# Layer 0's modulation in two halves, the loads of the start in another order, and new places for all stages

## The diff under test

Three things are done. Layer 0's modulation weights are loaded in two halves of 432 columns, and in each of the layers 0, 2 and 3 the steps that follow the product (copy of the split columns `ms`, transposes `mo`, copy and add of one `mv`) are made twice, once for attention's two vectors and once for the MLP's two. At the start, `half`, a tile of constants, has a semaphore of its own, and the second half of the modulation weights, QR's matrix, its helper matrices and the q and k gains are issued in a new step `wz` of the planned order, where they had stood in the fixed list ahead of it. All places of the tables are new numbers.

```diff
-PAIR = {"ln": (0.662, -2.829, 1.449, 1.012, -1.735, 1.64), "xh": (-0.398, -4.451, 2.966, -1.558, 2.058, 3.947),
...
+PAIR = {"ln": (-1.771, -2.252, -1.605, 1.661, -1.935, 3.474), "xh": (-0.19, -4.36, 3.103, -1.855, 2.524, 3.685),
...
-         "piece": -0.651, "wq 0": -13.098, "wf 0": -0.205, "wf step": 0.714, "wq 2": 8.148, "wf 2": -1.922, "wq 3": 0.415,
-         "x": -10.312, "x step": 0.066, "qr early": 1.295}
+         "piece": -0.767, "wq 0": -12.978, "wf 0": -0.65, "wf step": 0.802, "wq 2": 8.398, "wf 2": 0.019, "wq 3": 0.422,
+         "x": -12.235, "x step": 0.161, "qr early": 3.03}
...
-        for k, stage in enumerate(("ms", "mo", "mv")):
-            put(s + 0.2 + 0.05 * k, stage, l)
+        for hf in range(2):
+            for k, stage in enumerate(("ms", "mo", "mv")):
+                put(s + 0.2 + 0.2 * hf + 0.05 * k, stage, l, hf)
...
     def pieces(l, part, s, step):
         first = min(j for j, p in enumerate(PIECES) if p[0] == l and p[1] == part)
-        put(s - 0.3, "pk", l, part)
+        if l == 0 and part == "q":
+            put(s - 0.19, "wz")
+        put(s - 0.3 if l or part == "f" else s - 0.15, "pk", l, part)
         for j in range(first, last_piece(l, part) + 1):
             put(s + step * (j - first) - START["piece"], "wd", j)
...
             for l in (0,):
-                e.dma_start(MODS[l][0][0][:, 0:864], a[f"mod{l}"][0:128]).then_inc(SEM[f"d_mod{l}"], 16)
-                e.dma_start(MODS[l][0][1][:, 0:864], a[f"mod{l}"][128:145]).then_inc(SEM[f"d_mod{l}"], 16)
+                e.dma_start(MODS[l][0][0][:, 0:432], a[f"mod{l}"][0:128, 0:432]).then_inc(SEM[f"d_mod{l}"], 16)
+                e.dma_start(MODS[l][0][1][:, 0:432], a[f"mod{l}"][128:145, 0:432]).then_inc(SEM[f"d_mod{l}"], 16)
             xr = a["x"].rearrange("b t c -> t b c")
             e.dma_start(X[:, 0:G, :], xr[:, 0:G, :]).then_inc(SEM["d_x0"], 16)
-            e.dma_start(half[:], a["half"]).then_inc(SEM["d_small"], 16)
-            e.dma_start(gqk[:], a["gqk"].rearrange("a (h d) -> a h d", d=HD).to_broadcast([128, 32, HD])).then_inc(SEM["d_small"], 16)
-            e.dma_start(T1, a["qr"]).then_inc(SEM["d_qr"], 16)
-            e.dma_start(WY[:], a["wy"].rearrange("p (a b) -> p a b", a=8)).then_inc(SEM["d_qr"], 16)
+            e.dma_start(half[:], a["half"]).then_inc(SEM["d_half"], 16)
             for stage, i in steps["sp"]:
-                if stage == "mw" and i[0]:
+                if stage == "wz":
+                    e.dma_start(MODS[0][0][0][:, 432:864], a["mod0"][0:128, 432:864]).then_inc(SEM["d_modb"], 16)
+                    e.dma_start(MODS[0][0][1][:, 432:864], a["mod0"][128:145, 432:864]).then_inc(SEM["d_modb"], 16)
+                    e.dma_start(T1, a["qr"]).then_inc(SEM["d_qr"], 16)
+                    e.dma_start(WY[:], a["wy"].rearrange("p (a b) -> p a b", a=8)).then_inc(SEM["d_qr"], 16)
+                    e.dma_start(gqk[:], a["gqk"].rearrange("a (h d) -> a h d", d=HD).to_broadcast([128, 32, HD])).then_inc(
+                        SEM["d_small"], 16)
+                elif stage == "mw" and i[0]:
...
             for stage, i in steps["dve"]:
                 if stage == "ms":
-                    l = i[0]
+                    l, hf = i
                     k = LAY.index(l)
                     mr, mrs = MODS[l][1:]
-                    w.wait_ge(*at("mod_cp", k, 1))
+                    w.wait_ge(*at("mod_cp", k, hf))
...
-                    for q, kind in enumerate((SH_A, SC_A, SH_M, SC_M)):
+                    for q in (2 * hf, 2 * hf + 1):
+                        kind = (SH_A, SC_A, SH_M, SC_M)[q]
...
                 elif stage == "mv":
-                    l = i[0]
-                    k = LAY.index(l)
-                    w.wait_ge(*at("mod_t", k))
+                    l, hf = i
+                    k, r = LAY.index(l), slice(2 * hf, 2 * hf + 2)
+                    w.wait_ge(*at("mod_t", k, hf))
...
                 elif stage == "mo":
-                    l = i[0]
+                    l, hf = i
                     k = LAY.index(l)
                     mr, mrs = MODS[l][1:]
                     bk = take(stage, i)
-                    w.wait_ge(*at("mod_cp", k, 1))
-                    w.wait_ge(*at("mod_rs", k))
-                    for q, kind in enumerate((SH_A, SC_A, SH_M, SC_M)):
+                    w.wait_ge(*at("mod_cp", k, hf))
+                    w.wait_ge(*at("mod_rs", k, hf))
+                    for q in range(2):
+                        kind = (SH_A, SC_A, SH_M, SC_M)[2 * hf + q]
```

More of the change, by code:

```diff
@@ L423 @@
[L423 to L434, removed]
-         "piece": -0.651, "wq 0": -13.098, "wf 0": -0.205, "wf step": 0.714, "wq 2": 8.148, "wf 2": -1.922, "wq 3": 0.415,
-         "x": -10.312, "x step": 0.066, "qr early": 1.295}
+PAIR = {"ln": (-1.771, -2.252, -1.605, 1.661, -1.935, 3.474), "xh": (-0.19, -4.36, 3.103, -1.855, 2.524, 3.685),
+        "xt0": (-1.642, -1.808, -0.621, -1.766, -1.025, -0.804), "xe0": (-4.089, -5.261, -1.365, -2.879, -3.229, -9.815),
+        "xt1": (-1.502, -1.685, -0.544, -0.642, -0.907, -0.428), "xe1": (-3.774, -3.598, 0.014, -1.56, -2.841, -9.227),
+        "xs": (-0.437, -1.151, 3.639, 0.816, 1.917, -6.197)}
@@ new lines @@
+TILE = {"qkv": (-1.154, -0.789, 0.091, -1.081, -0.171, -0.716), "v": (-3.647, -0.872, 1.482, 4.661, 3.936, 3.178),
[14 rows of a table added]
+GROUP = {"mln": (-8.063, -3.785, -7.548, -3.774, -9.434, 2.162), "mxh": (-0.999, 2.284, 2.254, 4.807, 0.709, 5.025),
+         "mxt": (0.222, -0.538, -0.457, -7.161, -1.41, -9.129), "mxe": (4.744, 1.524, 0.849, -10.38, 4.496, 7.413),
+         "mxs": (-24.234, -18.281, -8.221, -17.377, -8.856, -24.45), "rt": (1.762, 2.519, -10.792, -20.286, -12.404, -27.89),
+         "bi": (-3.106, -1.96, 6.451, -25.496, 1.635, -21.865)}
@@ new lines @@
+EXPERT = {"up": (1.365, -1.623, -3.817, -4.355, 1.26, 2.538), "ue": (-15.99, -17.09, -9.503, -8.084, -3.405, -10.574),
+          "gm": (-11.449, -9.671, 1.824, 6.987, 0.428, 0.427), "dn": (1.773, 1.633, 5.286, 6.86, 3.735, 3.771),
+          "de": (3.64, 1.977, 6.298, 5.471, 4.424, 13.431)}
+STEP = {"mxt": (1.175, 0.733, 0.887), "up": (0.082, 0.975, 0.078), "dn": (1.852, 2.258, 0.032), "expert": (-6.967, -15.113, 0.9)}
+START = {"layer 2": 4.168, "layer 3": 6.031, "mlp": (2.608, 1.32, 3.889), "mlp last": (-1.214, 2.913, 5.633),
+         "mlp step": (4.104, -1.947, -1.901), "rot": 3.143, "rot step": 0.709, "qr": -0.612, "qr step": 0.381, "e1": -5.687,
+         "e1 step": 0.995, "e2": 12.263, "e3": -4.341, "e5": 1.002, "e6": 2.716, "sq": 7.255, "sq step": 1.436, "q1": 1.657,
+         "q2": -4.941, "switch": 0.404, "lend": -0.362, "mod 0": 0.377, "mod 2": 2.129, "mod 3": 2.667, "gates": -9.464,
+         "piece": -0.767, "wq 0": -12.978, "wf 0": -0.65, "wf step": 0.802, "wq 2": 8.398, "wf 2": 0.019, "wq 3": 0.422,
+         "x": -12.235, "x step": 0.161, "qr early": 3.03}
@@ L578 @@
 SEM = {}
-PER = {"mod_mm": 2, "mod_cp": 2, "rtv": 2, "cc": 2, "qc": 2, "xsh": 2, "mxsh": 2, "xh": 2, "xhp": 2, "mxhp": G, "mxh": G, "mxt": G, "mxe": 2 * G, "bi": 2,
+PER = {"mod_mm": 2, "mod_rs": 2, "mod_t": 2, "mod_tv": 2, "mod_ok": 2, "mod_cp": 2, "rtv": 2, "cc": 2, "qc": 2, "xsh": 2, "mxsh": 2, "xh": 2, "xhp": 2, "mxhp": G, "mxh": G, "mxt": G, "mxe": 2 * G, "bi": 2,
        "dn": 2, "de": 2, "madd": 2, "rxt": G, "rxe_v": G, "rxe_a": G, "rv": 2, "re": 2, "sq": 4, "sqc": 4,
@@ L705, in program @@
                      "d_ga1 d_ga2 d_gm0 d_gm1 xhp mxhp z_h me d_mr0 d_mr1 d_first d_small d_late z_pool ml z_oc d_ot0 d_ot1 d_oc0 "
-                     "d_oc1 d_os0 d_os1 d_rb0 d_rb1 qea qev wyt wya wyd d_sg2 bi bq").split():
+                     "d_oc1 d_os0 d_os1 d_rb0 d_rb1 qea qev wyt wya wyd d_sg2 bi bq d_modb d_half").split():
             SEM[name] = st.enter_context(nc.semaphore("m_" + name))
@@ L765, in over @@
             if stage == "mo":
-                return [at("mod_tv", LAY.index(i[0]))]
+                return [at("mod_tv", LAY.index(i[0]), i[1])]
             if stage == "s1":
@@ L948, in gpsimd_program @@
             e.memset(sc[:], 0.0).then_inc(SEM["z_pool"], 1)
-            w.wait_ge("d_small", 32)
+            w.wait_ge("d_half", 16)
             count = [0]
@@ L1036, in modulate @@
             def modulate(l, f, b, dst1, dst2, bk, s1, v1, s2, v2):
-                w.wait_ge(*at("mod_ok", LAY.index(l)))
+                w.wait_ge(*at("mod_ok", LAY.index(l), f // 2))
                 if l == 0:
@@ L1053, in scalar_program @@
                         w.wait_ge("d_gs2", 16)
-                        w.wait_ge(*at("mod_t", 1))
-                        w.wait_ge(*at("mod_rs", 1))
+                        w.wait_ge(*at("mod_t", 1, 1))
+                        w.wait_ge(*at("mod_rs", 1, 1))
                     e.copy(MODS[l][1][:, 432 * hf:432 * hf + 432], bank["ma", i][0:32, 0:432]).then_inc(SEM["mod_cp"], 1)
@@ L1188, in scalar_program @@
                         w.wait_ge("d_gs3", 16)
-                        w.wait_ge(*at("mod_t", 2))
```

(45 more changed lines are left out.)

## The program it belongs to

```python
def block(x, c, ...):                       # layers 0, 2 and 3 (layer 0 has gains on q and k)
    mod = silu(c) @ w_mod + b_mod           # (32, 6*144)
    sh_a, sc_a, g_a, sh_m, sc_m, g_m = split(mod, 6)
    h = ln(x) * (1 + sc_a) + sh_a           # attention's half of the modulation
    q, k, v = heads(h @ w_qkv + b_qkv)      # 16 heads of 9 channels
    q, k = ln(q) * g_q, ln(k) * g_k         # layer 0 only
    x = x + g_a * (softmax(q @ k.T / 3) @ v @ w_proj + b_proj)
    h = ln(x) * (1 + sc_m) + sh_m           # the MLP's half of the modulation
    x = x + g_m * (gelu(h @ w1 + b1) @ w2 + b2)
    return x                                # layer 3: 4 experts, the 2 best of each token, mixed by gates

def rotation(x, c, P, W, b):                # layer 1
    U = qr(P).Q                             # P is 144 x 64
    R = expm(skew(silu(c) @ W.T + b))       # one 64 x 64 matrix for each sample
    z = x @ U
    return x + (z @ R - z) @ U.T
```

## Where the time went without the edit

| | before |
|---|---|
| time, median of 2 runs | 1340.72 us (1339.63 to 1341.8) |
| the profiled execution's own time | 1343.88 us |
| its span in the profile | 1342.1 us |
| TensorE matmuls, busy | 1249.0 us (93%) |
| VectorE, busy | 927.6 us (69%) |
| ScalarE, busy | 898.7 us (67%) |
| GpSimd, busy | 623.8 us (46%) |
| DMA queue of the loads and stores, share of 16 engines | 19.8% |

### One profiled run, no edit

How to read it: one execution, slowest core, us unless ns; L and a number is a source line. 1 busy time by engine, 2 the same in 40 slices (tenths; PEclk the granted TensorE clock), 3 DMA queues, 4 the chain that set the end, 5 groups by cost and what they waited for, 6 DMA issues and landing times. The chain is left out here.

```text
span 1342.1 us, 35778 instructions
## 1 busy us (share of the span) xinstructions
PE 1249.0 (93%) x13172; PEld 1028.3 (77%) x13172; DVE 927.6 (69%) x2757; ACT 898.7 (67%) x1786; POOL 623.8 (46%) x734
## 2 busy tenths in 40 slices
PE   8999989899889999789999998899999999999998
PEld 6567767677767676677777777778888888888897
DVE  6888888898885565778777766875565656564431
ACT  3765777877766556667766767766777677767542
POOL 5784687877675331123332333435434242523431
PEclk9999999999988899889999988999999999999999
DMA  6331111112111102432222222221120221212100
GB/s 191 83 100 36 44 48 43 47 48 60 40 42 41 57 19 63 121 84 68 63 66 57 63 57 64 64 61 48 32 55 29 55 58 36 51 33 61 47 7 27
DMA packets 98066, 76.11 MB, mean 57 GB/s; under 512 B 25536, under 2 KB 83179, under 8 KB 97766
## 3 DMA queue, kind: packets, MB, share of 16 engines
q1 hardware_dynamic: 97894, 73.83, 19.8%
HBM read 43.27 MB, written 28.95 MB: 54 GB/s over the span
## 5 line engine op out<-in xcount | busy, mean ns | idle before, releaser
L1815 PE MATMUL p_B<-s_pC,s_H 128*128 128x144 f32 x1880 | 247.9, 288 | 0.2 <-DVE s_GA L1451 0.2
L1432 DVE TENSOR_REDUCE s_MX<-p_S 128x16 f32<-128x2048 f32 x96 | 219.4, 2285 | 39.0 <-PE p_S L1747 38.2
L1815 PEld LDWEIGHTS p_B<-s_pC,s_H 128*128 128x128 f32 x1880 | 236.1, 190 | 5.0 <-issue 1.8
L1141 ACT ACTIVATE s_Pm<-p_S 128x2048 f32<-128x2048 f32 x96 | 180.3, 1878 | 40.8 <-PE p_S L1761 40.3
L991 POOL TENSOR_TENSOR s_s<-s_s,s_half 128x32 f32<-128x32 f32 x32 | 175.2, 5476 | 19.6 <-DVE s_s L1400 19.2
L1192 ACT ACTIVATE s_H<-p_B,s_pC 128x512 f32<-128x512 f32 x198 | 132.1, 687 | 54.8 <-PE p_B L1681 52.9
L987 POOL TENSOR_TENSOR s_OC<-s_OC,s_RB 72x256 f32<-72x256 f32 x96 | 71.4, 744 | 199.4 <-DMA s_RB<-sums 199.3
L1687 PE MATMUL p_B<-s_eye,s_QK 128*128 128x128 f32 x760 | 114.6, 284 | 5.8 <-DVE s_QK L1419 2.8
L960 POOL TENSOR_SCALAR s_XHA<-s_X,s_MVA,s_VEA 128x48 f32<-128x48 f32 x96 | 53.6, 571 | 108.7 <-PE p_B L1721 107.8
L1687 PEld LDWEIGHTS p_B<-s_eye,s_QK 128*128 128x128 f32 x760 | 87.7, 144 | 20.5 <-issue 5.7
L995 POOL TENSOR_TENSOR s_X<-s_X,s_GA 128x144 f32<-128x144 f32 x96 | 49.1, 514 | 116.1 <-DVE s_GA L1451 115.9
(11 more groups left out here) (330 smaller groups left out, 3052.9 us busy)
## 6 DMA issues: line engine op xcount, KB each, us to landing
heads<-s_OT SPq DMA_DIRECT2D x96, 256.0 KB, 2.3
s_GM<-gates SPq DMA_DIRECT2D x48, 144.0 KB, 3.3
s_GA<-gates SPq DMA_DIRECT2D x96, 72.0 KB, 3.0
s_OC<-heads SPq DMA_DIRECT2D x192, 36.0 KB
s_RB<-sums SPq DMA_DIRECT2D x192, 36.0 KB
s_QT<-s_MS SPq DMA_DIRECT2D x192, 8.0 KB
s_SG<-in_main SPq DMA_DIRECT2D x33, 72.0 KB, 2.1
out<-s_X SPq DMA_DIRECT2D x8, 288.0 KB, 4.7
```

The lines of the kernel that those rows point to most:

```text
L1141: e.activation(Pm[n % 2][:, :], bank["s2", i][:, :], ACT.Exp, scale=SCALE).then_inc(SEM["ex"], 1)
L1432: e.tensor_reduce(MX[n % 2][:, :], bank["s1", i][:, :].rearrange("p (h k) -> p h k", h=NH), AX.X, ALU.max, negate=True).then_inc(SEM["mx"], 1)
L1815: ins = e.matmul(bk[:, 256 * i2:256 * i2 + C], hb[0:n, c, 128 * t:128 * t + 128], w2[l][0:n, 5 * x + c, :], start=(c == 0), stop=(c == 4))
```

## A guess before measuring

The prediction took VectorE to bound the start and TensorE to be busiest later, full in layer 3 with idle time before it. Its sum was 1340.7 - 1.5 (start) - 3.2 (new places) = 1336.0 us, range 1324 to 1347.

## Timing with the edit

New time over old: 1.014, so slower.

The kernel after takes 1361.64 us (median of 11 runs, 1351.37 to 1367.39), the kernel before 1341.65 us (10 runs, 1337.89 to 1349.65). The ratio is 1.014, with a 95% interval of 1.0108 to 1.0173: slower by 20 us. The profiled execution took 1365.93 us (span 1364.1 us), at the slow end of its kernel.

A forecast was written before the change was run, and what follows sets the result against it.

The forecast's parts named there:

- the new places give back 3 us: Before layer 3's dense part: the new order wins 3 us of some 86 us of idle TensorE in 900 us.
- The way to the other side: On chip, a few waits longer than planned cost TensorE's clock once more: about 1347 us; no chance of its own given.
- the start gains 1.5 us: At the start: attention's half moves VectorE work into its idle time and halves loads before the first tile; 1 to 2 us.
- the two parts act apart: Whole kernel: the start's gain (1.5 us) and the new places' gain (3.2 us in the sum) are separate and add.
- that QR's matrix is still issued ahead of the Q, K, V weights: At the start: wz at -13.17 precedes the weight pieces' first load at -12.21, so the pieces come no earlier by the places.
- that layer 3 would not change: In layer 3: the new places can hardly help, as TensorE is busy 99.61 of 100 us at full clock.

## Afterwards

### Why the prediction was wrong

The forecast was 1336 us with a range of 1324 to 1347 us, so a gain of 5 us; measured were 1361.64 us, 20 us slower than before.

- **Main cause.** The new order lets TensorE's clock fall to half at about 48.5 us for 34 of 35 us (PEclk 0.51 in the stretch of 48 to 83 us, 0.95 before). In that time it has 177 matmul records instead of 319, and the row maximum of the fifth attention tile came at 101.7 us instead of 87.1, though the first had been 1.3 us early. With 21 filling matmuls of the identity put into the kernel after, and no order changed, the clock stayed at 1.00 there, that row maximum came at 90.5 us and the kernel took 1349.69 us: 12 of the 20 us by the medians, 8 by the ratios to the kernel before. The other way round, with 18 such matmuls taken from the kernel before, a run that lost its clock near there (0.89 up to 48 us, 0.71 from 48 to 83 us) took 1355.2 us with that row maximum at 97.1 us; the median of ten such runs was 1346.67 us, 5 us above the kernel before.
- **The step that failed: the new places give back 3 us.** The forecast (3 us in its text, 3.2 in its sum) priced an order by TensorE's idle time, 86 us before 900 us of the span, and took 3 us of it. Nothing of it came back: up to layer 3's first row maximum TensorE idles 80.0 us, before 79.8. What moved is its busy time up to there, from 743.7 to 765.1 us, with 32 matmul records fewer. The term had no clock in it. An order also sets where TensorE waits and where the plan fills: an idle 0.85 us and 0.24 us close together at 46 to 48 us came right ahead of 34 us at half clock, and the new plan has 18 fills fewer than the old one. Which of the two tips the clock was not separated.
- **The way to the other side was named and sized too small.** That a new order may cost TensorE's clock once more, to 1347 us, is what happened, but for 34 us in one piece and some 61 us over the span (141.9 against 80.5), where the forecast had pictured one short fall as in the kernel before. At 0.33 to 0.41 us for each us at half clock, as runs of one and the same kernel show, 61 us are an estimated 20 to 25 us; the two profiled executions differ by 22.0 us (1365.93 and 1343.88).
- **The step that failed: the start gains 1.5 us.** VectorE did begin attention's half 2.4 us sooner (10.62 against 13.03 us), but then waited 2.05 us for the transposes, and the chain over the weight pieces ended at 19.70 us where it had ended at 19.58. The first Q, K, V matmul started at 25.19 us, before at 25.21. The VectorE work of the modulation did move forward in part, but in VectorE's order the chain of pieces stands behind the copies of both halves, the last of which started at 13.48 us, so it began no sooner (13.77 us, before 13.50).
- **The step that failed: the two parts act apart.** With the old places and the new steps the kernel took 1416.95 us, with the new places and the old steps 1398.98 us. Neither of the two parts has a price of its own, and neither alone brings the fall near 48 us: from 48 to 83 us the clock is 0.95 in the first of these kernels and 1.00 in the second.
- **What held:** that QR's matrix is still issued ahead of the Q, K, V weights (in the kernel after it is the tenth transfer issued, their first piece the fifteenth), and that layer 3 would not change: from its first row maximum to its last it takes 418.0 us, before 420.0.

The Trainium skill, in "TensorE: Matmul & The Clock Gate", in the part on the HAM clock gate, says that the array's clock is at half by default, that activity releases it, and that time spent at half clock costs about half its length. The traces agree on the two levels: the same two matmuls took 1.04 us at 40 us and 1.91 us at 49 us. The measured price is at that half or below it: around 34 us at half clock the kernel after went from 1.3 us ahead to 14.5 us behind, 15.8 us, while the 21 fills that kept the clock up there brought the row maximum only 11.2 us forward, and over whole runs 0.33 to 0.41 us were measured for each us at half clock.

**Open:** the 9 us that stay when the clock is held up between 48 and 83 us. Waiting is ruled out up to layer 3: TensorE idles 79.5 us up to its first row maximum, before 79.8, and is busy 10.2 us longer with 9 matmul records more (8314 and 8305), where layer 3 starts 10.0 us later. That kernel's profiled run, its slowest, took 13.3 us more than that of the kernel before and has 28 us more at half clock over the span (0.960 and 0.970), which at 0.33 to 0.41 us each is an estimated 9 to 11 us. So the clock of later stretches is the likeliest cause, but no run held it up there without adding work: 230 fills at every wait seen brought the clock to 0.976 and TensorE's busy time to 1294.0 us, and took 1370.29 us. Open too is why this fall lasted 34 us, where the one of the kernel before, near 56 us, lasted 3.5 us.

### What to carry to other kernels

Where TensorE's clock follows its activity, price a reordering by where it puts TensorE's waits, and compare the granted clock of the two traces by stretch before anything else; busy time alone showed 34.8 of 35 us in the worst stretch. Compare idle time at equal work (up to the same operation), not at equal time: at 900 us the new order seemed to idle less (82.9 us, before 86.4), only because it had done less by then. Twenty-one matmuls that do nothing, ahead of and in the stretch of a fall, paid back 8 to 12 us; 230 of them, one set at every wait, cost more than they gave. Numbers fitted to one list of steps are not a setting that can be carried to another: here the two mixed combinations were 4 and 6% slower than the kernel before.

### What the runs showed of the hardware

Small changes on TensorE decided whether its clock held. With five more matmuls the clock still fell, some 7 us later, and was at half for 24 us; with 21 it did not fall between 48 and 83 us. Without them it stayed at half for 34 us although the profile has TensorE busy 34.83 of 35 us. And it differs between executions of the same instructions: with 18 fills removed from the kernel before, ten runs spread over 20 us (1335.3 to 1355.2 us, clock 0.976 to 0.954), the fastest of them as fast as any run of the kernel before beside it.
